# Row numbers for register-addressed fetches kept as 16-bit integers in a graph attention kernel

## What was changed

The arrays that hold the row numbers become 16-bit. Their transfers read the low half of every 32-bit source number, at the same number of elements. The register loads are written as before and read 16-bit elements. Everything else is as it was.

```diff
-I32, U32 = mybir.dt.int32, mybir.dt.uint32
+I32, U32, I16 = mybir.dt.int32, mybir.dt.uint32, mybir.dt.int16
...
-        row_idx, row_idx_sp = sb("row_idx", [1, P + ACT_SHARE], I32), sb("row_idx_sp", [1, P + SP_SHARE], I32)
-        end_idx, end_idx_sp = (sb(n, [1, P], I32) for n in ("end_idx", "end_idx_sp"))
+        row_idx, row_idx_sp = sb("row_idx", [1, P + ACT_SHARE], I16), sb("row_idx_sp", [1, P + SP_SHARE], I16)
+        end_idx, end_idx_sp = (sb(n, [1, P], I16) for n in ("end_idx", "end_idx_sp"))
...
+        src_low = src.bitcast(I16).rearrange("(e two) -> e two", two=2)
+        assert N < 2 ** 15
+
         def load_row_idx(eng, first_edge, numbers, loaded, rows=slice(0, P)):
-            nodes = src[bass.ds(first_edge + GROUP, GROUP)].rearrange("(o p g) -> o p g", o=1, g=G)[:, rows, G - 1]
+            nodes = src_low[bass.ds(first_edge + GROUP, GROUP), :].rearrange("(o p g) two -> o p g two", o=1, g=G)[:, rows, G - 1, 0]
```

## The program it belongs to

```python
h = relu(layernorm(x))
Q, K, V = h @ WQ + bQ, h @ WK + bK, h @ WV + bV         # (N, 8, 8)
Eh = edge_attr @ WE + bE                                 # (E, 8, 8)
score = K[src] * Q[dst] / sqrt(8) * Eh
score = exp(clip(score.sum(-1, keepdims=True), -5, 5))
out = x + segment_sum(V[src] * score, dst, num_segments=N)
```

## Baseline

| | |
|---|---|
| median of 3 runs | 2045.92 us (2044.6 to 2046.57) |
| profiled execution | 2049.26 us, span 2046.9 us |
| GpSimd (POOL) busy | 1540.4 us, 75% of the span |
| TensorE (PE) busy | 1563.5 us, 76% |
| VectorE (DVE) busy | 1247.1 us, 61% |
| ScalarE (ACT) busy | 186.8 us, 9% |
| rows fetched one by one | 2592 by ScalarE, 2016 by SP |

### Profiler output for the unedited kernel

How to read it: one execution, slowest core, us unless ns; L and a number is a source line. 1 busy time by engine, 2 the same in 40 slices (tenths; PEclk the granted TensorE clock), 3 DMA queues, 4 the chain that set the end, 5 groups by cost and what they waited for, 6 DMA issues and landing times. The chain is left out here.

```text
span 2046.9 us, 48241 instructions
## 1 busy us (share of the span) xinstructions
PE 1563.5 (76%) x9945; PEld 1305.7 (64%) x9945; DVE 1247.1 (61%) x2694; ACT 186.8 (9%) x738; POOL 1540.4 (75%) x1636
## 2 busy tenths in 40 slices
PE   6988877777778777878776867777777767777776
PEld 4767666566666666766665656666666656666665
DVE  6769666566566566565565665655555555555555
ACT  3331000000000000000000000000000000000000
POOL 7777777777777777777777777777777777777776
PEclk9999788788687778777778787867777777767766
DMA  8654333333333333333333333333333333333332
GB/s 191 159 128 115 96 98 98 91 97 97 91 96 97 91 97 97 91 97 93 95 96 92 96 97 91 97 92 91 97 89 89 96 91 90 92 90 95 92 91 63
DMA packets 248405, 201.83 MB, mean 99 GB/s; under 512 B 137125, under 2 KB 220665, under 8 KB 247995
## 3 DMA queue, kind: packets, MB, share of 16 engines
q0 software_dynamic: 52000, 103.98, 20.1%
q10 hardware_dynamic: 65884, 56.02, 9.4%
q1 hardware_dynamic: 130236, 39.30, 8.2%
HBM read 182.69 MB, written 19.62 MB: 99 GB/s over the span
## 5 line engine op out<-in xcount | busy, mean ns | idle before, releaser
L524 POOL DMA_INDIRECT acc<-kv_table,idx_slot x1172 | 1109.1, 946 | 357.8 <-issue 343.4
L524 POOL DMA_INDIRECT kv<-kv_table,idx_slot x369 | 349.1, 946 | 112.7 <-issue 111.1
L1301 PE MATMUL wide<-msg,onehot 128*64 128x64 f32 x1664 | 160.6, 248 | 293.3 <-DVE shift L1020 286.3
L1286 PE MATMUL bank_pair<-qx_win,onehotT 128*128 128x128 f32 x1664 | 337.9, 371 | 31.3 <-DMA qx_win<-qx_table 23.9
L1248 PE MATMUL bank_pair<-w_edge,attrT 128*128 128x128 f32 x1664 | 357.5, 382 | 0.0
L1301 PEld LDWEIGHTS wide<-msg,onehot 128*64 128x64 f32 x1664 | 130.5, 156 | 349.0 <-DVE shift L1020 278.6
L1248 PEld LDWEIGHTS bank_pair<-w_edge,attrT 128*128 128x128 f32 x1664 | 303.8, 274 | 68.3 <-issue 68.3
L1286 PEld LDWEIGHTS bank_pair<-qx_win,onehotT 128*128 128x128 f32 x1664 | 319.0, 285 | 37.5 <-DMA qx_win<-qx_table 27.6
L1310 PE MATMUL wide<-msg,onehot 128*64 128x64 f32 x1664 | 197.9, 258 | 131.8 <-ACT carry L653 118.6
L1009 DVE TENSOR_TENSOR msg<-acc,wide 128x512 f32<-128x512 f32 x155 | 106.6, 688 | 261.2 <-ACT wide L648 243.2
L1310 PEld LDWEIGHTS wide<-msg,onehot 128*64 128x64 f32 x1664 | 145.7, 159 | 168.1 <-ACT carry L653 135.2
(11 more groups left out here) (115 smaller groups left out, 1281.4 us busy)
## 6 DMA issues: line engine op xcount, KB each, us to landing
attr<-in_edge_attr ACTq DMA_DIRECT2D x207, 256.0 KB
acc<-kv_table SPq DMA_DIRECT2D x1536, 0.5 KB
acc<-kv_table ACTq DMA_DIRECT2D x1536, 0.5 KB
acc<-kv_table,idx_slot POOLq DMA_INDIRECT x1176, 2.6
kv<-kv_table ACTq DMA_DIRECT2D x1056, 0.5 KB
qx_win<-qx_table SPq DMA_DIRECT2D x416, 32.0 KB
kv<-kv_table SPq DMA_DIRECT2D x480, 0.5 KB
out<-out_win SPq DMA_DIRECT2D x416, 16.0 KB
```

The lines of the kernel that those rows point to most:

```text
L524: pool.indirect_dma_start(kv[k][:, t, :], None, kv_table, bass.IndirectOffsetOnAxis(idx_slot[k][:, t:t + 1], 0)).then_inc(kv_gathered[k], 16)
L1286: last = nc.tensor.matmul(qe_ps[s][:, 2 * g * F:2 * (g + 1) * F], onehotT[s][:, g, :], qx_win[k % QX][:, 0:HALVES, :].rearrange("k h f -> ...
L1301: last = nc.tensor.matmul(win_ps[lower, :], onehot[k % HOT][:, g, 0, :], msg[k % 2][:, g, 0, :], start=g == 0, stop=first and g == G - 1)
```

## A guess before measuring

The prediction took GpSimd's gathers to bound the kernel: their 1928.7 us, the head and the 9.5 us tail stay, the change adds about zero, giving 2045.5 us, range 2039 to 2054 us.

## Measured

New time over old: 1.1623, so slower.

The changed kernel took 2376.04 us, median of five runs (2373.84 to 2384.98), against 2045.66 us for the kernel before beside it: 1.1623 times as long, with a 95% interval from 1.161 to 1.1636. The profiled execution has a span of 2371.9 us, 325.0 us more than before.

The account below looks back on a forecast made before the run.

Parts of the forecast that it names:

- the two-byte transfers cost nothing: Transfers bringing the row numbers: same count of elements, 746 ns of issue on ScalarE, and they come turns ahead.
- a load of two bytes might take half as long, and twice as long at the worst: ScalarE's register loads, 160 with median 1.207 us: halved would save some 97 us, doubled would add 193 us.
- the term for ScalarE's loads: ScalarE's register loads, about 193 us in all: the change in their time from reading two bytes in place of four.
- the middle case: ScalarE's loads halved: some 97 us saved there, but VectorE would then wait for gathers, which would not end sooner.
- the worst one: ScalarE's 16-bit loads taking twice as long: 193 us more on ScalarE, of which half may reach GpSimd's slots.
- GpSimd's back-to-back gathers bound the kernel: GpSimd's gathers by index, 946 ns each with 0.30 us of issue between: 1928.7 us of the 2046.9 us span.
- fifteen waits of VectorE for ScalarE: VectorE from 1000 to 1160 us: waits for ScalarE of 42.8 us, read as over fifteen turns.
- the opposite outcome: 16-bit loads twice as long delay slots GpSimd waits for: about 2140 us; slower by over 0.2% had chance 0.14.
- a moderately dearer load would be taken up by the waits for gathers: ScalarE's loads: VectorE's waits for gathers, 40.5 + 10.7 us after 1890 us, would absorb a moderate increase.
- about 9.5 us are left behind the last gather: End of the kernel: last gather starts at 2036.47 us, takes 0.95 us; about 9.5 us remain for last sums and store.
- only ScalarE's loads mattered: Register loads: the prediction counted ScalarE's 160, about 193 us, and gave no time for SP's.
- the sum: The change's total effect on the path: about zero, with gathers of 1928.7 us, head and 9.5 us tail all staying.

## Afterwards

### Why the prediction was wrong

The main cause of the loss is that a register load of up to 16 row numbers takes 3.576 us on ScalarE when the numbers are 16-bit and 1.207 us when they are 32-bit, and that ScalarE's load lies in the turn, the work on 1024 edges that the kernel does 208 times. With ScalarE's numbers alone kept in 16 bits, and SP's in 32, the kernel took 2381.07 us, as much as with both (2376.04 us).

**That the two-byte transfers cost nothing** was right. With them alone, and 32-bit loads, the kernel took 2044.88 us against 2045.64 us.

**That a load of two bytes might take half as long, and twice as long at the worst,** is the first step that failed, and the one that made the loss: the term for ScalarE's loads was 97 us saved in the middle case, wrong in sign, and 193 us more in the worst one, half of the 384 us that came. A load took 2.96 times as long. The trace before had no 16-bit load from which this could be read. Elements put four bytes apart changed nothing (3577 ns), and neither did unsigned numbers (3584 ns). Of ScalarE's 160 loads 12 are short, 1.89 to 1.92 us after and 0.73 to 0.76 us before, as many as there are loads of 8 numbers, which 216 numbers in steps of 16 leave over. By these a number costs (3576 - 1893)/8 = 210 ns in 16 bits and (1207 - 729)/8 = 60 ns in 32 bits, an estimate. The fixed part, about 210 to 250 ns, hardly differs.

The Trainium skill, page "DMA: Bandwidth & Descriptors", section "Latency and other measured facts", puts the floor of a `tensor_load` at about 600 ns. The shortest 32-bit loads of the kernel before agree, at 729 ns; where loads came in pairs the shortest took 552 ns, so in this kernel it is no strict floor.

**That GpSimd's back-to-back gathers bound the kernel** is the second step that failed: it was so at the end of the kernel, and the prediction took it for the whole. The gathers ran back to back, but up to 16 turns ahead of their use, and until 1300 us nothing waited for them: from 300 to 1300 us VectorE waited 283.9 us for ScalarE. The turns went at 9.09 us, the gathers at 9.7 us a turn, so the lead of the gathers was used up. Only after 1300 us did VectorE wait for gathers (174.6 + 40.5 + 37.3 us in the three largest rows). The prediction had the sign of it before it, fifteen waits of VectorE for ScalarE from 1000 to 1160 us, 42.8 us in all (it read them as fifteen turns), and no wait for a gather in that stretch, and used it only for the opposite outcome.

**That a moderately dearer load would be taken up by the waits for gathers** failed with it. A wait at the end of the kernel takes up only what the end can spare. ScalarE's 168 loads, the 160 that the prediction counted and eight of the last round, took 583.2 us in place of 199.6 us in the profiled executions. That is 384 us more, and 325 us of it came out as time; 59 us were taken up. In the first two thirds there was little to take it up: a turn went from 9.09 to 11.24 us, 2.15 us more, against some 2.00 us of longer load. The opposite outcome that was named, 2140 us for a load twice as long, had the load in the turn and the slots that come free late, but not the turns left behind the last gather, and let half of the addition pass. With every number loaded twice on ScalarE in 32 bits, 167 us of loads were added and the kernel took 2150.27 us, 105 us more.

**That about 9.5 us are left behind the last gather** whatever ScalarE does was wrong: 137.4 us were left from its start, where the kernel before had 10.4. Once the turns are slower than the gathers, GpSimd keeps its lead up to what the 16 buffers allow, and the turns that it is ahead must still be done behind its last gather; 137.4 us are about 12 turns of 11.24 us. In the run with ScalarE's 32-bit loads doubled, where a turn took 9.80 us, GpSimd was not delayed at all, and the 102 us from the start of its last gather made the whole loss of the profiled execution.

**That only ScalarE's loads mattered,** as the sum had no term for SP's, was too narrow. SP's loads alone, in 16 bits, brought the kernel to 2269.25 us, through stores that VectorE waited 354.2 us for. In the changed kernel this is hidden behind ScalarE's longer turn.

What makes a 16-bit number dearer to load inside the engine stays open; the runs show only that it is the element's width. What part of the longer turn comes from TensorE's lower granted clock, 0.72 in place of 0.78 from 300 to 1300 us, is not shown either.

### What to carry to other kernels

Numbers that go into registers are better kept in 32 bits, even where 16 would hold them; if a source is 16-bit, a transfer into the low halves of zeroed 32-bit words cost nothing here. An engine that runs ahead through a ring of buffers can be busy without a gap and not be the bound: ask stretch by stretch whether its consumer ever waits for it, and how much lead is left at the end. ScalarE, shown as 9% busy before the change and 8% after it, set the pace with register loads and transfer issues, which the busy column leaves out; its rows in the view by line have them, and after the change they are 24% and 15% of the chain of waits.

### What the runs showed of the hardware that was not expected

- A register load of 16-bit elements took 3.576 us on ScalarE and 3.696 us on SP at the median, against 1.207 and 1.417 us for 32-bit elements, whether signed or not, and whether two or four bytes apart.
- 32-bit loads issued in pairs on ScalarE had a median of 1.042 us and a minimum of 0.552 us, against 1.207 and 0.729 us for single ones.
- Moving only two of every four bytes made the issue of the transfers neither shorter nor longer (744 and 746 ns), but the one transfer on ScalarE whose landing both profiles have landed 4.03 us after the start of its issue in place of 2.66 us.
